# Attention heads of a fused block: the next head's scores ahead of this head's probability transposes

**Profile.** The page is one execution under the profiler, slowest core; times in us unless marked ns, Lnnn a source line. Parts: engine busy times, 40 slices in busy tenths (PEclk is TensorE's granted clock), DMA queues, the critical chain, the costliest instruction groups (busy, mean ns, idle before and its releaser), DMA issues.

```text
span 319.4 us, 5481 instructions; the slowest of 8 cores (318.3 to 319.4 us)
## 1 busy us (share of the span) xinstructions
PE 313.3 (98%) x2009; PEld 280.8 (88%) x2009; DVE 228.8 (72%) x410; ACT 216.6 (68%) x374; POOL 150.6 (47%) x110
## 2 busy tenths in 40 slices
PE   8999999999999999999999999999999989999996
PEld 8888899989989989888889999998988789899995
DVE  3698577655653754958988788888998657977654
ACT  3586776675775774668978687787776666947540
POOL 1347783295298297380734462544314543353410
PEclk9999999999999999999999999999999999999999
DMA  4822326736526526140240311303200523565701
GB/s 141 240 114 90 112 86 186 232 99 192 189 79 193 173 94 193 70 167 32 69 138 5 128 69 66 129 5 131 68 0 24 175 77 124 173 194 166 234 27 66
DMA packets 11456, 37.92 MB, mean 119 GB/s; under 512 B 1547, under 2 KB 1803, under 8 KB 11430
## 3 DMA queue, kind: packets, MB, share of 16 engines
q1 hardware_dynamic: 11286, 37.32, 36.3%
q10 hardware_dynamic: 144, 0.26, 0.3%
HBM read 37.05 MB, written 0.52 MB: 118 GB/s over the span
## 4 chain that ended last, share of the span: by engine, by line
PE 93%; DVE 4%; ACT 1%; issue 1%; POOL 0%; DVEq 0%
PE PS L138 20%; PE PS L140 19%; PE PS L139 19%; PE PS L376 13%; PE PS L1342 5%; PE PS L1368 2%; PE PS L424 2%; PE PS L1369 2%; PE PS L1371 2%; PE PS L1168 2%; PE PS L1258 2%; PE PS L1203 1%; DVE XN L1032 1%; PE PS L1177 1%; PE PS L1321 1%; PE PS L344 1%
## 5 line engine op out<-in xcount | busy, mean ns | idle before, releaser
L291 POOL TENSOR_TENSOR W_lo<-RAW,W_hi 128x1024 fp32r<-128x1024 f32 x37 | 90.3, 2444 | 69.7 <-ACT W_hi L286 68.2
L286 ACT ACTIVATE W_hi<-RAW 128x1024 fp32r<-128x1024 f32 x67 | 70.6, 1056 | 14.7 <-DMA RAW<-wd 7.0
L138 PE MATMUL PS<-XTh,W_hi 128*128 128x256 f32 x200 | 56.9, 285 | 0.1
L139 PE MATMUL PS<-XTl,W_hi 128*128 128x256 f32 x200 | 56.6, 283 | 0.0
L140 PE MATMUL PS<-XTh,W_lo 128*128 128x256 f32 x200 | 56.6, 283 | 0.0
L291 DVE TENSOR_TENSOR W_lo<-RAW,W_hi 128x1024 fp32r<-128x1024 f32 x30 | 40.0, 1337 | 15.8 <-ACT W_hi L286 15.5
L138 PEld LDWEIGHTS PS<-XTh,W_hi 128*128 128x128 f32 x200 | 38.3, 192 | 1.1 <-DVE XTl L360 0.5
L139 PEld LDWEIGHTS PS<-XTl,W_hi 128*128 128x128 f32 x200 | 38.3, 192 | 0.6
L140 PEld LDWEIGHTS PS<-XTh,W_lo 128*128 128x128 f32 x200 | 38.3, 192 | 0.0
L376 PE MATMUL PS<-W_hi,CTX_OR_PROBS 128*128 128x512 f32 x124 | 33.7, 396 | 0.0
L476 POOL TENSOR_TENSOR RK<-SSK,NHALF 128x4 f32<-128x4 f32 x16 | 20.2, 1263 | 24.2 <-DVE SSK L461 24.2
(11 more groups left out here) (188 smaller groups left out, 797.4 us busy)
## 6 DMA issues: line engine op xcount, KB each, us to landing
RAW<-wb SPq DMA_DIRECT2D x24, 512.0 KB, 3.4
RAW<-wd SPq DMA_DIRECT2D x20, 512.0 KB, 3.6
RAW<-wc SPq DMA_DIRECT2D x16, 512.0 KB, 3.6
RAW<-wkv SPq DMA_DIRECT2D x7, 512.0 KB, 5.9
RAW<-wkv SPq DMA_DIRECT2D x2, 256.0 KB, 2.8
X<-x SPq DMA_DIRECT2D x2, 256.0 KB, 6.5
RAW<-wa SPq DMA_DIRECT2D x1, 256.0 KB, 4.3
RAW<-ctx_t ACTq DMA_DIRECT2D x1, 256.0 KB, 4.5
```

The source lines that it names most:

```text
L138: nc.tensor.matmul(out, a_hi, b_hi, start=first, stop=False)
L139: nc.tensor.matmul(out, a_hi, b_lo, start=False, stop=False)
L286: nc.scalar.activation(W_hi[:, i % RING, :], RAW[:, slot, :], ACT.Copy).then_inc(w_hi, 1)
L291: ops.tensor_tensor(W_lo[:, i % RING, :], RAW[:, raw_of(i)[0], :], f32(W_hi[:, i % RING, :]), ALU.subtract).then_inc(w_lo[LO_ON_VECTOR[i]], 1)
```

**Starting point.**

| what | value |
|---|---|
| time, median of 3 runs | 321.04 us (320.92 to 321.49) |
| profiled execution: its time | 321.12 us |
| its span on the slowest core | 319.4 us |
| PE busy | 313.3 us, 98% of the span |
| DVE busy | 228.8 us, 72% |
| ACT busy | 216.6 us, 68% |
| POOL busy | 150.6 us, 47% |
| the chain that ended last, by engine | PE 93%, DVE 4%, ACT 1% |
| the eight transposes of one head (L1342), mid-loop, in that chain | 0.87 us |
| granted TensorE clock, all cores | 1.0 |

**Reference program.**

```python
def _L1_xattn_ref(hidden_states, encoder_hidden_states, Wq, Wk, Wv, Wo, gq, gk):
    ...
    q = rmsnorm(q, gq)
    k = rmsnorm(k, gk)
    scores = jnp.einsum('bqhd,bkhd->bhqk', q, k) * scale
    attn = jax.nn.softmax(scores, axis=-1)
    out = jnp.einsum('bhqk,bkhd->bqhd', attn, v)
    out = out.reshape(B, Sq, H * D)
    return out @ Wo
x = x + jnp.tanh(g_xattn[1]) * _L1_xattn_ref(_layernorm(x, axis=-1), ctx_1024, ...)
```

**Patch.** On TensorE `scores(h + 1)` moves ahead of `probs_t(h)`. On VectorE the two maxima of head h+1 and the normalisation of its first tile move ahead of both low parts of head h's probabilities; the second tile's normalisation stays behind them. On ScalarE the first exponential of head h+1 moves ahead of the two copies of the transposed probabilities, and the second goes right behind them, ahead of the weight tiles and of the query copies.

```diff
@@ ScalarE, loop over heads
                     if h:
                         head_hi(h - 1)
+                    if h + 1 < H:
+                        exps(h + 1, 0)
                     for j in range(2):
                         act.wait_ge(c_t_mm, 2 * h + j + 1)
                         if h and j == 0:
                             act.wait_ge(pv_mm, h)
                         nc.scalar.activation(CP[:, 0, 512 * j:512 * (j + 1)], PS[:, T_BANK + j, :], ACT.Copy).then_inc(c_t_hi, 1)
+                    if h + 1 < H:
+                        exps(h + 1, 1)
                     for tile in FIRST_RELEASES.get(h, []):
                         tile_after(act, tile)
                     if h == 0:
                         tile_after(act, ("Wq", 0))
-                    if h + 1 < H:
-                        exps(h + 1, 0)
                     if 0 < h < H - QUERY_LEAD and h % 2 == 0:
                         copy_queries((h + QUERY_LEAD) // 2, 1)
                         square_queries((h + QUERY_LEAD) // 2, 1)
-                    if h + 1 < H:
-                        exps(h + 1, 1)
@@ VectorE
-                def normalise(h):
-                    for t in range(T):
+                def normalise(h, tiles):
+                    for t in tiles:
...
                     if h:
                         head_lo(h - 1)
-                    if h == 1:
-                        kv_vector(dve, GAP_FILL[7])
-                    probs_lo(h, 0)
                     if h + 1 < H:
                         for t in range(T):
                             maximum(h + 1, t)
-                    probs_lo(h, 1)
+                        normalise(h + 1, [0])
+                    if h == 1:
+                        kv_vector(dve, GAP_FILL[7])
+                    for j in range(2):
+                        probs_lo(h, j)
                     if h + 1 < H:
-                        normalise(h + 1)
+                        normalise(h + 1, [1])
@@ TensorE
-                    probs_t(h)
                     if h + 1 < H:
                         scores(h + 1)
+                    probs_t(h)
```

More of the change, by code:

```diff
@@ L1051, in _ @@
                     maximum(0, t)
-                normalise(0)
+                normalise(0, range(T))
                 kv_vector(dve, GAP_FILL[6])
```

**Predicted.** TensorE was taken to bound the heads nearly alone. Low-query stalls of 5.2 us, less about 1.2 us of removed normalisation waits, gave net about 4 us on 321.04: 325.0 us, range 321.8 to 327.8 us.

**Outcome.** New time over old: 1.0199, so slower.

The changed kernel took 327.73 us (median of 5 executions, 326.97 to 328.10) against 320.92 us for the kernel before beside it: 1.0199 times as long, 95% interval 1.0185 to 1.0213.

A forecast was written before the change was run, and what follows sets the result against it.

The forecast's parts named there:

- TensorE's lost cover for the low queries: Before even iterations' scores: eight transposes (0.87 us) had hidden the low-query wait; without them TensorE idles about 1 us at head 12.
- TensorE bounds the heads, and little can be won: In the heads: TensorE bounds nearly alone; transposes' weight loads waited 1.7 us for normalised probabilities, about 1.2 us comes back.
- ScalarE waits about 1.3 us for the first exponential's bias, and what follows is late: Odd iterations: after that wait, weight tiles and query copies end about 0.8 us into the next head, shifting the even iteration.
- The stalls show in front of the scores that read the low queries, 5.2 us in sum: Net low-query stalls: 0.9 us at head 1, 0.2 at 3, 0.6 each at 5, 7, 9, 1.8 at 11, 0.5 at 13.
- Head 1: 0.9 us: Iteration at head 1: a stall of 0.9 us on the low queries, net of before.
- The last heads: 0.5 us at iteration 13, less a part of the gain: Iteration 13: a 0.5 us stall on the low queries; the gain is about 1.2 us from removed normalisation waits over all heads.
- The sum: Over the heads: 5.2 us of low-query stalls against about 1.2 us back from normalisation waits, net about 4 us slower.

**Why the prediction was right in direction and short in size.**

The main cause: in the new order the scores of the next head start a serial chain over VectorE and ScalarE (maximum 0.7 us, bias, exponential 0.75, two copies 1.1, exponential, tile, query copies), ScalarE can do nothing until the chain's first bias comes, and all its other work stands behind. It stood idle for 22.7 us in front of the exponentials, 10.6 us before the change. A pair of heads with two weight tiles takes that chain 13.8 us, also for heads 9 and 10, where TensorE has so much less to do that the kernel before took 12.23 us. Changes at three points of this chain, TensorE's order unchanged, made the heads shorter than 112.17 us. With the weight tiles behind the second exponential moved into ScalarE's idle time they took 110.61 us, and the pair 9 and 10 took 13.00 us. With the first maximum drawn forward they took 111.59 us, and the wait for the query copy fell from 1.10 to 0.24 us. With scores that never wait for the low queries of a later pair they took 111.02 us. That TensorE's lost cover for the low queries is not enough to explain the time follows from the last of these, and from the kernel with TensorE's old order put back under the new orders of VectorE and ScalarE: the cover returned and the kernel still rose to 335.95 us. That the chain also explains the part of the 6.08 us that none of these gave back is read from the waits in the trace and not shown by a run.

Point by point:

- **TensorE bounds the heads, and little can be won.** Right for the kernel before. The forecast gain was about 1.2 us from waits for normalised probabilities; TensorE's time over the transposes of heads 0 to 14 fell by 2.05 us. In the changed kernel TensorE no longer bounds the heads nearly alone: each stretch of the heads is longer all the same, and its share of the chain that ended last fell from 93% to 82%.
- **ScalarE waits about 1.3 us for the first exponential's bias, and what follows is late.** Right, and sized right: 1.34 and 1.54 us in the two kinds of heads; its idle time there rose from 10.6 to 22.7 us over the kernel.
- **The stalls show in front of the scores that read the low queries, 5.2 us in sum.** This step failed, as to place and size. It held the right chain, but named one of its ends. The wait in front of the scores was 0.7 us at head 1 and about 0.26 us at each of six later pairs, 2.3 us in sum, and with scores that never wait for later pairs' queries the heads became only 1.15 us shorter; the largest late one was in front of the query transposes of head 10, 1.26 us beyond TensorE's normal pitch (1.10 us in the row), since the query copy had itself become late. From head 8's output to head 12's 2.4 us more had been forecast (0.6 us in front of the scores in iteration 9, 1.8 in iteration 11) and 2.04 were measured, but 1.58 of them before head 10's output and only 0.46 after it: one round of heads earlier than forecast.
- **Head 1: 0.9 us.** Too small; the stretch to head 2's output grew by 1.70 us. The sum has no term for what the diff moves behind the maxima and a normalisation on VectorE: the V evacuation, for which the first output product waited 0.94 us, and the low probabilities, for which `heads_out` of head 0 waited 0.47 us. With the V evacuation alone put back in front, the heads became 0.51 us shorter.
- **The last heads: 0.5 us at iteration 13, less a part of the gain.** Too small. From head 12's output to the first residual 1.19 us more were measured (0.83 and 0.36). At head 14 `heads_out` waited 0.71 us for the low probabilities, and at head 15 the output product waited for the last weights' low part, which GpSimd could only start after ScalarE's later tile. Both had been left out of the sum.
- **The sum.** About 4 us were forecast, 6.08 measured in the heads. That the time still lies inside the range of 321.8 to 327.8 us, at its upper edge, is partly luck: the stalls in front of the scores were forecast at more than twice their size, and the waits for V, for the low probabilities, for the query copies and for the last weights were left out. The difference of the times, 6.8 us, is larger because the time is that of the slowest core and a short clock drop on single cores adds up to 2 us there: in the two executions without such a core the changed kernel took 326.97 and 327.14 us.

Two sections of the Trainium skill bear on this. The Trainium skill, page "Perfetto Trace Analysis", section "Tensor Engine Instruction (MATMUL, LD_WEIGHTS)", says that ScalarE and VectorE work their queues strictly in order, while TensorE can draw weight loads forward. The trace agrees: ScalarE stood idle for 1.54 us in head 9 with a weight tile behind the waiting exponential, and used that time once the tile was written ahead of it. The Trainium skill, page "ScalarE: Activation LUTs", section "Rules for kernel authors", budgets about 0.3 us and 0.83 ns per element for an activation, by estimate 0.72 us for 512 elements; the exponential took 0.75 us here.

What stays open: the single changes brought back 0.51 to 1.56 us each and were not run together, so how far they add up, and how much of the 6.08 us is left behind them, isn't shown. The waits of `heads_out` for the low probabilities (0.47 us at head 0, 0.71 at head 14) have two possible causes that no run separates: ScalarE's copies come behind the late exponential, and VectorE works the normalisation of the next head's first tile before the low parts. At head 14 the copies began at 247.62 us and took 1.07 us for both halves, and VectorE was in that normalisation from 247.95 to 248.70 us. No kernel with the low parts ahead of it, and everything else in the new order, was run.

**What to carry to other kernels.**

When TensorE runs at 98% and its order is changed to start the next round of work earlier, the in-order engines behind it need their order read again as one chain for a whole period: head of the chain, idle time in front of it, and what stands behind it. Look for the one instruction that the engine waits for, and count everything written after it as late by that wait, including weight tiles and evacuations that have nothing to do with the change. A period that stays the same where the busiest engine has less work (13.8 us here, with two output rows, about 1.4 us of matmuls, fewer) says that another chain sets it. And where VectorE's order changes too, look at every instruction that moves back, here the low probabilities and the V evacuation, and ask who waits for it.

**What the runs showed of the hardware.**

Single cores lose the full TensorE clock for a few microseconds just behind the heads, and not always the same ones. Busy times in windows of the same execution of the changed kernel (us; PE, PEld, DVE, ACT, POOL busy, then the granted clock), core 1 and then core 4:

```profile
260.00:262.00 2.00, 1.12 (x11) 0.94 (x9) 1.14 (x5) 0.81 (x1) 0.91 (x3) 1.00 0.65 262
262.00:264.00 2.00, 1.52 (x11) 1.00 (x10) 2.00 (x5) 1.66 (x4) 0.00 (x0) 1.00 0.00 0
264.00:266.00 2.00, 2.00 (x19) 2.00 (x18) 1.24 (x2) 0.60 (x1) 1.32 (x1) 1.00 0.00 0
```

```profile
260.00:262.00 2.00, 1.13 (x9) 0.74 (x7) 1.18 (x4) 1.00 (x2) 0.78 (x2) 1.00 0.59 234
262.00:264.00 2.00, 1.52 (x9) 1.20 (x9) 2.00 (x6) 1.70 (x4) 0.00 (x0) 0.87 0.00 0
264.00:266.00 2.00, 2.00 (x12) 2.00 (x11) 1.02 (x1) 0.36 (x1) 1.56 (x1) 0.50 0.00 0
```

Core 4 was granted 0.87 on average between 262 and 264 us and 0.50, the lower level (1.2 GHz), between 264 and 266 us. Core 1 kept 1.00, though TensorE had been busy about equally long in both from 260 to 264 us (1.13 and 1.52 us of 2 against 1.12 and 1.52). The stretch behind the heads took 68.76 us on core 4 instead of 67.2. Executions of the kernel before have such cores too. Why it strikes one core and not another was not found.
